# A causal attention stage of a decoder: five steps per unit instead of four, another order of work on each engine, both normalisations on ScalarE, the residual summed by TensorE

## The edit

- The stage's pipeline has a lag of 5 steps where it had 4. The work of TensorE on a unit, and that of ScalarE behind it, comes one step later than the mixing of its rows. q has two buffers.
- Both norms are applied by ScalarE (`ln_result`), as scale times input plus a shift. VectorE makes the negated mean, GpSimd multiplies it by the root.
- The residual is summed in the bank of the output product: TensorE multiplies x3 by the identity into bank 7 ahead of the product with wo. VectorE's addition into `r4` is gone, and the moments of the second norm are taken from the bank.
- On TensorE, ScalarE and VectorE the list of a step has a new order. The lists are whole below on the side of the new kernel; of the old ones, which stand above, only the first and last lines of long removed parts are left.

```diff
         C["t2q"] = arena_y.take([P, H1, T])
         C["t2k"] = arena_y.take([P, H1, T])
         C["e"] = arena_y.take([P, 2, UB * H1, S])
         C["pT"] = arena_y.take([P, UB * H1, S])
         C["oF"] = arena_y.take([P, H1, T])
...
         C["less"] = arena_y.take([P, UB * H1])
...
+        C_LAG = 5
 
...
+        def ln_shift(dve, u, stats, sems):
+
+            done(dve, sems[0], u, 2)
+            done(dve, sems[2], u.back(1), 2)
+            nc.vector.tensor_scalar(stats[:, :, 9:10], stats[:, :, 7:8], LN_EPS, None, ALU.add)
+            nc.vector.tensor_scalar(stats[:, :, 10:11], stats[:, :, 6:7], -1.0, None, ALU.mult).then_inc(sems[1], 1)
+
+        def root_and_shift(pool, u, stats, sems):
+
+            done(pool, sems[1], u)
+            done(pool, sems[3], u.back(1))
+            nc.gpsimd.tensor_tensor(stats[:, :, 8:9], stats[:, :, 9:10], minus_half[:, :, :], ALU.pow).then_inc(sems[2], 1)
+            pool.wait_ge(sems[2], u.n * 2 + 1)
+            nc.gpsimd.tensor_tensor(stats[:, :, 11:12], stats[:, :, 10:11], stats[:, :, 8:9],
+                                    ALU.mult).then_inc(sems[2], 1)
+
+        def ln_result(act, u, src, dst, stats, sems):
+
+            done(act, sems[2], u, 2)
+            for b in range(UB):
+                ins = nc.scalar.activation(dst[:, b, :], src[:, b, :], ACT.Identity, scale=stats[:, b, 8:9],
+                                           bias=stats[:, b, 11:12])
+            ins.then_inc(sems[3], 1)
+
         def c_gpsimd(pool):
-            def rope_sum(pool, u, dst, t2, s_t, s_r):
+            def rope_sum(u, dst, t2, s_t, s_r):
                 done(pool, s_t, u)
                 nc.gpsimd.tensor_tensor(dst[0:64], dst[0:64], t2[0:64], ALU.add).then_inc(s_r, 1)
 
             def step(t):
-                u = t.at(0, UNITS)
+                u, u0, u1, u4 = t.at(0, UNITS), t.at(1, UNITS), t.at(2, UNITS), t.at(5, UNITS)
+                if u4:
+                    root_and_shift(pool, u4, C_st4, ln4)
                 if u:
                     landed(pool, c_y, u.back(2), 4)
                     nc.gpsimd.tensor_copy(c_idx_t[:, u.p], slot_g[:, :, bass.ds(u.n * UB, UB)]).then_inc(c_idx, 1)
@@ -1332,14 +1357,11 @@
                                 out=C["y"][:, u.p, k, b, :], out_offset=None, in_=y_d,
                                 in_offset=bass.IndirectOffsetOnAxis(ap=c_idx_t[:, u.p, k, b:b + 1], axis=0),
                                 ).then_inc(c_y[u.p], 16)
-                u0, u1, u3 = t.at(1, UNITS), t.at(2, UNITS), t.at(4, UNITS)
                 if u0:
-                    rstd(pool, u0, C_st3, ln3)
...
+                    root_and_shift(pool, u0, C_st3, ln3)
+                if u1:
+                    rope_sum(u1, C["q"][:, u1.p], C["t2q"], c_qt, c_qr)
+                    rope_sum(u1, C["k"], C["t2k"], c_kt, c_kr)
             pipelined(pool, UNITS, C_LAG, step, unroll=4)
 
...
-                u0, u1, u2 = (t.at(k, UNITS) for k in range(3))
...
-                    done(pe, c_ex, u1.back(1))
+                u1, u2, u3 = (t.at(k, UNITS) for k in (2, 3, 4))
+                if u1:
+                    done(pe, c_x3, u1)
+                    done(pe, c_x3F, u1.back(1))
+                    to_feature(bank(0), C["x3"][:, u1.c % 4]).then_inc(c_x3T, 1)
+                if u3:
+                    done(pe, c_p, u3)
+                    done(pe, c_pTs, u3.back(1))
+                    for n in range(UB * H1):
+                        ins = nc.tensor.transpose(bank(5)[:, n * S:(n + 1) * S], C["e"][:, u3.p, n, :], ident)
+                    ins.then_inc(c_pT, 1)
+                if u1:
+                    done(pe, c_x3F, u1)
+                    project(u1, 1, "L1_attn_wq", c_q, (c_qt, c_q2))
+                if u2:
+                    done(pe, c_qr, u2)
+                    done(pe, c_kr, u2)
+                    done(pe, c_q2, u2)
+                    done(pe, c_k2, u2)
+                    done(pe, c_ex, u2.back(1))
 
                     nc.tensor.matmul(bank(4), ident_bf[:, :],
                                      causal_bf[:, None, :].broadcast_to([P, UB * H1, S]), start=True, stop=False,
@@ -1378,56 +1406,82 @@
                     for b in range(UB):
                         for h in range(H1):
                             n = b * H1 + h
-                            ins = nc.tensor.matmul(bank(4)[:, n * S:(n + 1) * S], C["q"][:, h, b * S:(b + 1) * S],
+                            ins = nc.tensor.matmul(bank(4)[:, n * S:(n + 1) * S],
+                                                   C["q"][:, u2.p, h, b * S:(b + 1) * S],
                                                    C["k"][:, h, b * S:(b + 1) * S], start=False,
                                                    stop=(n == UB * H1 - 1), skip_group_check=True)
                     ins.then_inc(c_S, 1)
-                if u0:
...
+                if u1:
+                    project(u1, 2, "L1_attn_wk", c_k, (c_kt, c_k2))
+                if u3:
+                    done(pe, c_pTs, u3)
+                    done(pe, c_vs, u3)
+                    done(pe, c_os, u3.back(1))
+                    for b in range(UB):
+                        for h in range(H1):
+                            ins = nc.tensor.matmul(bank(6)[:, h * T + b * S:h * T + (b + 1) * S],
+                                                   C["v"][:, u3.p, b, h * P:(h + 1) * P],
+                                                   C["pT"][:, b * H1 + h, :], start=True, stop=True)
+                    ins.then_inc(c_o, 1)
+                if u1:
+                    done(pe, c_vs, u1.back(1))
                     for b in range(UB):
                         for c in range(NC_):
                             ins = nc.tensor.matmul(bank(3)[:, b * D:(b + 1) * D], C["x3F"][:, c, b * S:(b + 1) * S],
                                                    w["L1_attn_wv"][:, c, :], start=(c == 0), stop=(c == NC_ - 1))
                     ins.then_inc(c_v, 1)
-                if u2:
-                    done(pe, c_pTs, u2)
-                    done(pe, c_os, u2.back(1))
+                if u3:
+                    done(pe, c_x4, u3.back(1))
+                    done(pe, c_os, u3)
                     for b in range(UB):
-                        for h in range(H1):
...
+                        nc.tensor.matmul(bank(7)[:, b * D:(b + 1) * D], ident, C["x3"][:, u3.c % 4, b, :],
+                                         start=True, stop=False)
                         for h in range(H1):
                             ins = nc.tensor.matmul(bank(7)[:, b * D:(b + 1) * D], C["oF"][:, h, b * S:(b + 1) * S],
-                                                   w["L1_attn_wo"][:, h, :], start=(h == 0), stop=(h == H1 - 1))
+                                                   w["L1_attn_wo"][:, h, :], start=False, stop=(h == H1 - 1))
                     ins.then_inc(c_wo, 1)
             pipelined(pe, UNITS, C_LAG, step, unroll=4)
 
         def c_scalar(act):
             def step(t):
-                t = t.back(1)
-                u0, u1, u2 = (t.at(k, UNITS) for k in range(3))
+                u0, u1, u2, u3, u4 = (t.at(k, UNITS) for k in (1, 2, 3, 4, 5))
+                if u1:
+                    done(act, c_x3T, u1)
+                    done(act, c_v, u1.back(1))
+                    nc.scalar.activation(C["x3F"], chunks(bank(0)), ACT.Copy).then_inc(c_x3F, 1)
+                if u3:
+                    done(act, c_pT, u3)
+                    done(act, c_o, u3.back(1))
+                    nc.scalar.activation(C["pT"], heads(bank(5)), ACT.Copy).then_inc(c_pTs, 1)
+                if u4:
+                    landed(act, c_st, u4.back(2))
+                    ln_result(act, u4, seqs(bank(7)), C["x4"][:, u4.p], C_st4, ln4)
+                if u1:
+                    done(act, c_qt, u1)
+                    done(act, c_S, u1.back(2))
+                    nc.scalar.activation(C["q"][64:P, u1.p], bank(1)[64:P, :].rearrange("p (h t) -> p h t", h=H1),
+                                         ACT.Copy).then_inc(c_q2, 1)
+                if u2:
+                    done(act, c_sub, u2)
+                    done(act, c_pT, u2.back(2))
+                    done(act, c_sum, u2.back(2))
+                    for n in range(UB * H1):
+                        ins = nc.scalar.activation(C["e"][:, u2.p, n, :], heads(bank(4))[:, n, :], ACT.Exp,
+                                                   scale=1.0 / P, bias=C["less"][:, n:n + 1],
+                                                   accum_out=C["sum"][:, u2.p, n:n + 1])
+                    ins.then_inc(c_ex, 1)
+                if u3:
+                    done(act, c_o, u3)
+                    done(act, c_wo, u3.back(1))
+                    nc.scalar.activation(C["oF"], chunks(bank(6)), ACT.Copy).then_inc(c_os, 1)
+                if u1:
+                    done(act, c_kt, u1)
+                    done(act, c_S, u1.back(1))
```

(97 more changed lines are left out.)

## The program it belongs to

```python
x = _layernorm(x + moe(x))                      # the normalised input of the stage, "x3"
q = frac_rope(einsum('btm,mhd->bhtd', x, wq)) * 128 ** -0.5      # H = 2 heads of 128
k = frac_rope(einsum('btm,mhd->bhtd', x, wk)) * 128 ** -0.5      # half of each head is rotated
v = einsum('btm,mhd->bhtd', x, wv)
p = softmax(einsum('bhid,bhjd->bhij', q, k) - 1e30 * (i < j))
x = _layernorm(x + einsum('bhid,hdm->bim', p @ v, wo))           # "x4"
```

## Where the time went without the edit

| | before |
|---|---|
| median of 3 runs | 1699.34 us (1694.38 to 1700.98) |
| the profiled execution's own time | 1695.97 us |
| its span | 1694.2 us |
| busy over the span: PE, DVE, ACT, POOL | 1525.8, 1171.0, 771.3, 566.0 us |
| busy from 880 to 900 us (inside the stage): PE, DVE, ACT, POOL | 15.21, 17.68, 7.96, 13.53 us |
| busy from 820 to 840 us: PE, DVE, ACT, POOL | 16.46, 16.31, 7.38, 13.00 us |
| granted TensorE clock, the whole run | 0.972 |

### One profiled run, no edit

The page is one execution under the profiler, slowest core; times in us unless marked ns, Lnnn a source line. Parts: engine busy times, 40 slices in busy tenths (PEclk is TensorE's granted clock), DMA queues, the critical chain, the costliest instruction groups (busy, mean ns, idle before and its releaser), DMA issues.

```text
span 1694.2 us, 34283 instructions
## 1 busy us (share of the span) xinstructions
PE 1525.8 (90%) x12742; PEld 1357.6 (80%) x12742; DVE 1171.0 (69%) x2438; ACT 771.3 (46%) x1463; POOL 566.0 (33%) x647
## 2 busy tenths in 40 slices
PE   3888889999999999847777779999999999998997
PEld 2777777889999999836666558888878999998997
DVE  3899987565556555257888647877876777675774
ACT  5677732254445544313444434545443444443442
POOL 1666650221221111065666211211103444443443
PEclk9999999999999999969999979999999999999999
DMA  5122253413333221032222141222106545545443
GB/s 185 63 75 78 77 173 137 171 32 97 100 101 99 95 91 38 26 93 63 75 75 74 62 150 64 61 68 64 58 21 121 117 90 114 120 89 114 91 96 71
DMA packets 118837, 152.16 MB, mean 90 GB/s; under 512 B 10330, under 2 KB 103716, under 8 KB 118180
## 3 DMA queue, kind: packets, MB, share of 16 engines
q1 hardware_dynamic: 112548, 133.42, 28.4%
q0 software_dynamic: 6144, 16.79, 3.5%
HBM read 111.37 MB, written 38.80 MB: 89 GB/s over the span
## 4 chain that ended last, share of the span: by engine, by line
PE 45%; DVE 6%; issue 3%; ACT 2%; POOL 1%; DMA 0%; DVEq 0%; SPq 0%; POOLq 0%; ACTq 0%
PE psum L518 21%; PE psum L1713 4%; PE psum L1697 3%; PE psum L1355 3%; PE psum L1691 2%; PE psum L1674 2%; PE psum L485 2%; PE psum L493 2%; PE psum L477 2%; DVE arena_y L463 1%; DVE arena_y L1479 1%; PE psum L1381 1%; PE psum L2074 1%; PE psum L1668 1%; DVE C_st L437 1%
## 5 line engine op out<-in xcount | busy, mean ns | idle before, releaser
L2054 POOL TENSOR_TENSOR d_g_parts<-arena_w,d_g_parts 128x512 fp32r<-128x512 f32 x128 | 165.4, 1292 | 247.9 <-ACT d_g_parts L2186 247.8
L518 PE MATMUL psum<-d_v_high,d_g_parts 128*128 128x256 f32 x1024 | 204.4, 283 | 3.1 <-DVE arena_x L1846 3.0
L518 PE MATMUL psum<-d_x_parts,d_v_high 128*128 128x256 f32 x1024 | 193.8, 286 | 6.5 <-issue 4.8
L518 PE MATMUL psum<-m_w_high,m_h_parts 128*128 128x256 f32 x1024 | 188.0, 284 | 0.0
L1180 ACT ACTIVATE arena_x<-psum,b_e 128x512 f32<-128x512 f32 x128 | 88.3, 689 | 190.0 <-PE psum L518 89.2
L1108 POOL DMA_INDIRECT arena_x<-x_d,slot_row x64 | 66.4, 1037 | 313.9 <-PE psum L1154 243.2
L518 PEld LDWEIGHTS psum<-d_v_high,d_g_parts 128*128 128x128 f32 x1024 | 167.9, 191 | 3.8 <-issue 3.1
L518 PEld LDWEIGHTS psum<-d_x_parts,d_v_high 128*128 128x128 f32 x1024 | 159.0, 191 | 12.2 <-issue 6.0
L518 PE MATMUL psum<-m_xF_parts,m_w_high 128*128 128x512 f32 x512 | 160.2, 394 | 2.1 <-DVE m_xF_parts L513 2.1
L518 PEld LDWEIGHTS psum<-m_w_high,m_h_parts 128*128 128x128 f32 x1024 | 160.7, 192 | 0.0
L2194 ACT ACTIVATE arena_y<-psum 128x512 f32<-128x512 f32 x128 | 76.4, 597 | 181.8 <-PE psum L518 181.7
(11 more groups left out here) (268 smaller groups left out, 3645.8 us busy)
## 6 DMA issues: line engine op xcount, KB each, us to landing
arena_x<-wT_d SPq DMA_DIRECT2D x128, 256.0 KB, 5.4
arena_y<-in_L_ffn_w SPq DMA_DIRECT2D x16, 1024.0 KB, 8.0
x_d<-arena_x SPq DMA_DIRECT2D x32, 256.0 KB, 2.3
kv_d<-arena_x SPq DMA_DIRECT2D x16, 512.0 KB, 2.9
y_d<-arena_x SPq DMA_DIRECT2D x16, 512.0 KB, 9.3
arena_x<-kv_d SPq DMA_DIRECT2D x16, 512.0 KB, 3.3
arena_x<-in_x SPq DMA_DIRECT2D x16, 256.0 KB, 2.9
arena_x<-in_ctx SPq DMA_DIRECT2D x16, 256.0 KB, 3.0
```

Source lines behind the costliest of these rows:

```text
L518: ins = nc.tensor.matmul(dst, left[a_], right[b_], start=start and k == 0, stop=stop and k == 2, skip_group_check=True)
L2054: nc.gpsimd.tensor_tensor(K["gP"][:, s % 4, 1], K["g"][:, s % 2], K["gP"][:, s % 4, 0].bitcast(F32), ALU.subtract).then_inc(d_gl, 1)
```

## On the chip

The edit cost 0.81% of the run time.

| | before | after |
|---|---|---|
| median | 1698.22 us, 6 runs (1694.38 to 1700.98) | 1710.67 us, 6 runs (1707.23 to 1716.44) |
| ratio to before | | 1.0081, 95% interval 1.0062 to 1.0101 |
| the profiled execution's own time, span | 1695.97, 1694.2 us | 1716.36, 1714.6 us |
| first and last maximum of scores in the stage | 749.89, 963.19 us | 752.09, 978.78 us |
| mean step between them (15 steps) | 14.22 us | 15.11 us |

What follows compares the result with a forecast made beforehand. The prediction took a chain through TensorE, VectorE and ScalarE, closing once per step, to set the attention stage's step: about 15.2 against 14.16 us. Over 16 steps that adds 16 us: 1699.3 + 16 = 1715 us, range 1699 to 1727.

Steps and rivals of the forecast that it cites:

- Work leaves VectorE: Causal attention stage, VectorE: four normalising operations and the residual addition go, two tiny ones come, some 3 us less per step.
- TensorE's two identity products: Causal attention stage, TensorE: two products by the identity added, half of one projection, about 0.9 us; no engine then full.
- The ring: Causal attention stage: chain from scores through VectorE and ScalarE to the next scores, closing once per step; links sum to 14.8 us.
- The step of 15.2 us: Causal attention stage: links of 14.8 us plus a dozen handovers at a few hundredths each make about 15.2 us.
- The growth: Causal attention stage: 1.0 us per step above 14.16, over 16 steps 16 us.
- Fill and drain add nothing: Ends of the causal attention stage: same dependences kept, so nothing added for the further step of lag.
- The rival: one link released earlier: Causal attention stage: step falls towards TensorE's own work, say 12.3 us; saves 30 us, giving 1670 us; chance of faster 0.12.

## Afterwards

### Why the prediction was right, and where its terms were not

The kernel became 12.5 us slower, 1710.7 for 1698.2 us, and the main cause is the new order of the lists. The change empties VectorE, but in its order one chain runs through TensorE, VectorE and ScalarE and closes once per step: scores, maximum, rotation of q, copy of q, exponentials, reciprocal, rotation of k, copy of k, first norm, probabilities, copies of v and x3, q projection, scores. At full clock it takes 14.48 us, where an ordinary step of the kernel before took 13.9. With two neighbouring items of ScalarE's list exchanged, exponentials ahead of the copy of q, a step took 12.28 us and the kernel 1662.7 us, 48 less than the changed one and 35 less than the one before. A second part is TensorE's clock, which fell to its lower level in every second step of the changed kernel.

- **Work leaves VectorE, and it doesn't matter.** The prediction took about 3 us per step off VectorE and gave it no gain. Right: from 880 to 900 us it is busy 12.5 instead of 17.7 us, and the steps are longer.
- **TensorE's two identity products, 0.9 us per step, cost nothing.** Right: with them left out the kernel took 1711.4 us, with them 1710.7.
- **The ring, link by link.** The prediction named the links of the chain above one after the other, and the trace shows the same links. Their sizes: probabilities were put at 1.4 us and took 1.17, projection with scores 3.3 and took 3.12; the norm was put at 0.9 us, between the operations of 128 and 512 columns, and took 1.09 for two (0.58 and 0.59 us each alone). ScalarE reads both scale and shift there from a column each. The Trainium skill, ScalarE: Activation LUTs, section What ACT_TABLE_LOAD costs, gives 186 ns plus 0.833 ns per column and 93 ns for each such operand; by that an estimate of 585 ns for 256 columns, and the trace's 580 and 593 ns agree within 2%.
- **The step of 15.2 us.** Here a step of the prediction failed: two errors cancelled. The ring at full clock was put at 15.2 us and measures 14.48, as handovers were added on top of links that were already rounded up. And nothing was allowed for the clock, which lengthened every second step to 16.2 us. The mean, 15.11, came out beside 15.2 by luck. The kernel before had its own dips, three in the loop, so its 14.2 us per step weren't free of them either: its ordinary step is 13.9. The growth, put at 1.0 us in 16 steps or 16 us, was measured as 12.5.
- **The clock.** The prediction had no term for it. The q projection took 3.68 us in place of 1.99 in every second step, with a granted clock of 0.50 in its midst. TensorE had waited 1.5 us for the copy ahead of the output product and 0.4 to 0.6 us at three places more in each step. With filler products in such waits the dips were gone from the loop, nearly every step took 14.49 us and the kernel 1705.8 us. That is 5 us less by the medians and 10 us less at the stage's last maximum in the traces, and the clock's part of the loss is known no better than that. The kernel before paid some 5 us for dips itself. The Trainium skill, TensorE: Matmul & The Clock Gate, tells in its first part of two rates, 1.2 and 2.4 GHz, and under HAM oscillation of kernels whose clock falls and rises again between groups of products. The trace agrees: the records of the granted clock hold 1 and one half and nothing between, and the fall recurs every 30.7 us.
- **Fill and drain add nothing.** Nearly right: the first maximum comes 2.2 us later, the last step is 1.2 us shorter.
- **The rival: one link released earlier, 12.3 us per step and 1670 us.** It didn't happen in the change; brought about by the exchange on ScalarE, it gave 12.28 us and 1662.7 us. That 1662.7 lies below 1670 is in part the last stage, whose instructions are the same and which took 6 us less in that trace than before the change.

Moving the scaling of the probabilities and the copy of v ahead of the copy of k on ScalarE, in place of the exchange, gave 1694.5 us and a step of 13.55 us; 12.7 had been expected. The transposes of x3, 0.67 us, had run beside them and took their place in the ring.

### What to carry to other kernels

Where several engines work in fixed lists on staggered units, write down the chain that returns to its own start one step later, across all lists, and sum it; relieving the fullest engine brings nothing if the new order closes a longer ring, and the exchange of two neighbouring items can be worth more than all the work moved. Before counting a link that is taken out, ask what ran beside it. Where TensorE stands on the ring and waits in each round, read its granted clock round by round: one half-clock projection on the chain cost 1.7 us.

### What the runs showed of the hardware

The clock's dips locked to the loop. In the changed kernel they came at 30.7 us, two steps (14.48 + 16.18 = 30.66), and each fell upon the same instruction group, the q projection, so that each was paid with 1.7 us. In the kernel before they came every 71.7 us, five steps, also on the q projection. With steps of 12.28 us and with those of 13.55 us no dip came in the loop after the first step, though in the latter the wait of 1.5 us ahead of the identity product stayed. The waits of TensorE per step, summed from 768 to 950 us, don't tell alone how often it falls: 3.2 us before (a dip in every fifth step), 2.9 us in the changed kernel (in every second), 2.3 us with steps of 13.55 (none), 1.2 us with steps of 12.28 (none). What decides the phase, and why the runs of the changed kernel spread from 1707 to 1716 us, wasn't tried.
